# One accumulator and one staging buffer in place of two, in the output matmuls of two feed-forward stages

**Profile.** One profiled execution on the slowest core, in us unless ns is written; L12 is line 12 of the kernel. 1 busy time (PEld: TensorE's weight loads), 2 busy tenths in 40 slices (PEclk: granted clock), 3 DMA queues, 4 the chain that ended last, 5 costly groups with the idle time before them and its releaser, 6 DMA issues.

```text
span 3121.2 us, 31197 instructions; the slowest of 8 cores (3106.4 to 3121.2 us)
## 1 busy us (share of the span) xinstructions
PE 2305.6 (74%) x11290; PEld 1082.0 (35%) x11290; DVE 942.4 (30%) x1837; ACT 513.3 (16%) x782; POOL 147.4 (5%) x282
## 2 busy tenths in 40 slices
PE   0477777712899899502299988999889998999864
PEld 0233333311444344201144433444344443444331
DVE  0244444466100500355323311332113321233133
ACT  0233333300220130000011111111111111111110
POOL 2000000000000000000000011000100001000000
PEclk9999999999999999855599999999999999999987
DMA  9300000010253252130022233122332223222342
GB/s 219 69 1 1 1 1 1 1 41 0 48 87 64 46 94 56 26 108 0 1 48 48 41 51 65 34 48 41 57 59 41 41 48 55 54 48 35 51 98 74
DMA packets 49813, 148.15 MB, mean 47 GB/s; under 512 B 4936, under 2 KB 7664, under 8 KB 47616
## 3 DMA queue, kind: packets, MB, share of 16 engines
q0 software_dynamic: 39808, 115.49, 21.3%
q1 hardware_dynamic: 9856, 30.66, 3.1%
HBM read 248.96 MB, written 8.42 MB: 82 GB/s over the span
## 4 chain that ended last, share of the span: by engine, by line
PE 67%; DVE 14%; ACT 6%; issue 6%; DMA 4%; SPq 3%; DVEq 1%; ACTq 0%; POOL 0%; POOLq 0%
PE ob L651 14%; PE hg L586 14%; PE hu L586 14%; PE hb L466 7%; PE hb L437 7%; DVE x0s L129 4%; PE ps L330 3%; ACT strb L139 3%; PE ppv L273 3%; DVE bn L129 3%; SPq L147 3%; ACT osb L139 2%; DVE strb L132 2%; DVE attnh L132 1%; PE ptm L293 1%
## 5 line engine op out<-in xcount | busy, mean ns | idle before, releaser
L586 PE MATMUL hg<-ubf,w1T 128*128 128x512 bf16 x2048 | 485.5, 380 | 17.6 <-DMA w1T<-w1tt 11.0
L651 PE MATMUL ob<-a,w2t 128*128 128x512 bf16 x2048 | 467.3, 385 | 38.5 <-ACT osb L139 26.8
L586 PE MATMUL hu<-ubf,w1T 128*128 128x512 bf16 x2048 | 483.9, 379 | 0.0
L129 DVE TENSOR_TENSOR x0s<-pbf,x0s 128x1024 f32<-128x1024 bf16 x80 | 97.9, 1224 | 945.8 <-PE pbf L683 514.6
L651 PEld LDWEIGHTS ob<-a,w2t 128*128 128x128 bf16 x2048 | 197.6, 99 | 281.9 <-issue 68.2
L586 PEld LDWEIGHTS hg<-ubf,w1T 128*128 128x128 bf16 x2048 | 200.2, 98 | 260.9 <-issue 22.0
L129 DVE TENSOR_TENSOR sg<-sg,crep 128x512 bf16<-128x512 bf16 x256 | 108.8, 425 | 596.4 <-ACT sg L139 575.8
L586 PEld LDWEIGHTS hu<-ubf,w1T 128*128 128x128 bf16 x2048 | 200.5, 98 | 242.0 <-issue 0.5
L139 ACT ACTIVATE sg<-hg 128x512 bf16<-128x512 f32 x256 | 152.9, 597 | 739.6 <-PE hu L586 739.6
L139 ACT ACTIVATE strb<-ps 128x640 bf16<-128x640 f32 (+4 forms) x320 | 187.5, 598 | 327.6 <-PE ps L330 327.6
L437 PE MATMUL hb<-ybf,w1buf 128*128 128x512 bf16 x1024 | 225.4, 383 | 13.3 <-ACT hsb L139 11.9
(11 more groups left out here) (64 smaller groups left out, 940.9 us busy)
## 6 DMA issues: line engine op xcount, KB each, us to landing
w1T<-w1tt POOLq DMA_DIRECT2D x64, 512.0 KB, 5.0
w2t<-w2tt POOLq DMA_DIRECT2D x128, 256.0 KB, 4.6
w1buf<-W1p POOLq DMA_DIRECT2D x32, 512.0 KB, 5.4
w2buf<-W2p POOLq DMA_DIRECT2D x16, 1024.0 KB, 9.6
x0s<-x SPq DMA_DIRECT2D x1, 8192.0 KB, 52.8
x0r<-x SPq DMA_DIRECT2D x1, 8192.0 KB, 29.5
out<-x0s SPq DMA_DIRECT2D x2, 4096.0 KB, 14.0
x0tm<-x0p POOLq DMA_DIRECT2D x20, 260.0 KB, 40.5
```

Of the source, the lines that this page charges most:

```text
L129: return self.vmark(getattr(self.nc.vector, name)(*args, **kw))
L586: ins = nc.tensor.matmul(hps[:], bass.AP(self.w1T, slot2 * 2048 + kc * 256 + hu * 128, [[2 * 2048, 128], [1, 128]]), self.ubf[:, kc, 512 * ...
L651: ins = nc.tensor.matmul(obp[:, (512 * nb if dsl == 0 else 0): (512 * nb if dsl == 0 else 0) + 512], self.w2t[:, dsl, eidx, 128 * jc:128 * ...
```

**Timings so far.**

| what | value |
| --- | --- |
| time, median of 2 runs | 3219.48 us (3210.05 to 3228.91) |
| the profiled execution, its own time | 3122.6 us |
| its span on the slowest core | 3121.2 us |
| spans of the 8 cores | 3106.4 to 3121.2 us |
| mean granted TensorE clock of the cores | 0.944 to 0.946 |
| PE busy | 2305.6 us (74%) |
| DVE busy | 942.4 us (30%) |
| ACT busy | 513.3 us (16%) |
| chain that ended last, share of PE | 67% |
| of it the MoE's second matmul (ob, L651) | 14% |
| of it the dense FFN's second matmul (hb, L466) | 7% |
| w2t load (256 KB), issue to landing | 4.6 us |

**Task.**

```python
# x: 2 x 8192 tokens of 1024
y = layernorm(x + sliding_attn(x, x, x, 256), g1, c1)     # 16 heads
z = layernorm(y + relu(y @ W1 + b1) @ W2 + b2, g2, c2)    # W1: 1024 x 4096
u = layernorm(x + z)
# MoE: 8 experts, top 2
logits = u @ Wg.T + bg
combine = normalised top-2 weights of softmax(logits)
for e in range(8):
    gate, up = split(u @ w1[e].T)                          # w1[e]: 2048 x 1024
    acc += combine[e] * ((silu(gate) * up) @ w2[e].T)      # w2[e]: 1024 x 1024
out = layernorm(u + acc)
```

**Modification.** The MoE's output matmul always accumulates in the full-width `ob` (`obs[0]`), in every unit, and copies it out with one 1024-wide activation. `ob2` stays allocated and is no longer used. In the dense FFN `ffsb` has one slot; ScalarE waits for the transposes of the unit before (`flip_mark[dc_g - 1]`) where it waited for those of the unit before that.

```diff
@@ phase_ffn
-                if dc_g >= 2:
-                    self.wait("scalar", self.sT, flip_mark[dc_g - 2])
+                if dc_g >= 1:
+                    self.wait("scalar", self.sT, flip_mark[dc_g - 1])
                 ev2_mark[dc_g] = self.sop_nw("activation", 
-                    self.ffsb[:, dslot, :], fb[:, 0:1024], AF.Identity,
+                    self.ffsb[:, 0, :], fb[:, 0:1024], AF.Identity,
                     bias=self.b2c[:, dc:dc + 1], scale=1.0)
...
-                        self.ffsb[:, dslot, 128 * tl:128 * tl + 128], self.idb[:])
+                        self.ffsb[:, 0, 128 * tl:128 * tl + 128], self.idb[:])
@@ phase_moe
-                    self.wait("tensor", self.sS, ob_user.get(dsl, 0))
-                    obp = self.obs[dsl]
+                    self.wait("tensor", self.sS, ob_user.get(0, 0))
+                    obp = self.obs[0]
                     for nb in range(2):
                         first = True
                         for eidx in range(2):
                             for jc in range(FC):
                                 ins = nc.tensor.matmul(
-                                    obp[:, (512 * nb if dsl == 0 else 0):
-                                        (512 * nb if dsl == 0 else 0) + 512],
+                                    obp[:, 512 * nb:512 * nb + 512],
...
-                        if dsl == 1 and nb == 0:
-                            om0 = self.tmark(ins)
-                            self.wait("scalar", self.sT, om0)
-                            self.wait("scalar", self.sT, oflip_prev)
-                            oev0 = self.sop_nw("activation",
-                                self.osb[:, 0:512], obp[:, 0:512],
-                                AF.Copy, bias=0.0, scale=1.0)
-                            self.wait("tensor", self.sS, oev0)
                     om = self.tmark(ins)
                     w2t_user[dsl] = om
                     self.wait("scalar", self.sT, om)
                     self.wait("scalar", self.sT, oflip_prev)
-                    if dsl == 0:
-                        oev = self.sop_nw("activation",
-                            self.osb[:], obp[:, 0:1024], AF.Copy, bias=0.0, scale=1.0)
-                    else:
-                        oev = self.sop_nw("activation",
-                            self.osb[:, 512:1024], obp[:, 0:512],
-                            AF.Copy, bias=0.0, scale=1.0)
-                    ob_user[dsl] = oev
+                    oev = self.sop_nw("activation",
+                        self.osb[:], obp[:, 0:1024], AF.Copy, bias=0.0, scale=1.0)
+                    ob_user[0] = oev
                     self.wait("tensor", self.sS, oev)
@@ build
-            self.ffsb = r2("ffsb", [128, 2, 1024], BF16)
+            self.ffsb = r2("ffsb", [128, 1, 1024], BF16)
```

**Forecast.** TensorE was taken to set the end of the MoE's second matmul, running units one after another with waits for ScalarE's copies. 3219.5 us less 20 us (32 odd units), with 0 us in the dense FFN, gave 3199 us, range 3165 to 3222.

**After the run.** Run time stayed within half a per cent, down by 0.48%.

| | before | after |
| --- | --- | --- |
| median time | 3219.48 us (10 runs) | 3107.77 us (11 runs) |
| fastest run | 3121.02 us | 3105.30 us |
| profiled execution, its own time | 3122.6 us | 3107.36 us |
| span of the slowest core | 3121.2 us | 3105.9 us |
| mean granted clock of the cores | 0.944 to 0.946 | 0.943 to 0.945 |

The ratio of after to before is 0.9952, with a 95% interval of 0.9939 to 0.9966; of 3122 us that is 15 us. The two medians are not to be compared with each other: six of the ten runs of before, the first two among them, and two of the eleven of after were slowed by a lower clock, and the ratio leaves such runs out. Put on the time that the prediction started from, the ratio gives 0.9952 x 3219.48 = 3204 us.

The account below looks back on a forecast made before the run.

Parts of the forecast that it names:

- a second filling and draining of the array: MoE second matmul, odd units: running the matmuls in two stretches costs 0.16 us of the 0.75 us removed per unit.
- the wait ahead of the transposes grows: MoE second matmul: every unit becomes an even unit, 8.89 us with one wait of 1.38 us before its transposes.
- the sum: Whole kernel: 3219.5 us less 20 us from the MoE's odd units and 0 us from the dense FFN, 3199 us.
- The second accumulator bought no overlap that could be lost: MoE second matmul: TensorE waited for each copy before its transposes and the next unit's matmuls anyway, so nothing is lost.
- 0 us in the dense FFN: Dense FFN, single staging buffer: the added wait on the previous unit's transposes is always met, costing 0 us.
- the gain of one unit: MoE second matmul: each of 32 odd units gets 0.6 to 0.65 us shorter, about 20 us in all.
- The strongest rival: MoE w2 loads: shorter odd units cause 32 more TensorE waits of 1.9 us, +61 - 20 us, 3260 us; slower: chance 0.01.

**Why the prediction was right, and what it sized too high.**

The prediction had the direction, the place and the mechanism right. It forecast 3199 us, 20 us less than the 3219.5 us that it started from. Measured was a ratio of 0.9952 (0.9939 to 0.9966), 15 us of 3122, which on the prediction's start is 3204 us.

**The main cause.** In the MoE's second matmul, every other unit had a PSUM accumulator of half the width, so that TensorE stopped halfway for 0.84 us until ScalarE had emptied it, and its matmuls, in two stretches in place of one, took 0.16 us more. The prediction put the 0.16 us down to a second filling and draining of the array; the traces show the time (3.62 + 3.61 against 7.07 us) and not its cause. With the wide accumulator in every unit the stop is gone. It is shown by putting it back: with one wide accumulator and the halfway wait restored, the kernel took 1.0001 times the time of before (0.9992 to 1.0011), its odd units the 9.46 us of before. With the MoE part of the change alone the ratio was 0.9956 (0.9944 to 0.9969), so nothing measurable came from elsewhere.

**That the wait ahead of the transposes grows was in the sum, and held.** The sum priced the new odd unit as an even one, with its longer wait. The single 1024-wide copy takes 1.02 us where the last 512-wide one took 0.60, and TensorE's wait for it is 1.38 us where it was 0.95. So of the 1.00 us that a halfway stop costs, 0.43 us came back at the end of the unit: the odd unit went from 9.46 to 8.89 us. With two 512-wide copies and no stop between them the odd unit took 8.46 us and the kernel 0.9916 (0.9902 to 0.9930), which shows the two terms apart.

The Trainium skill says in Perfetto Trace Analysis, Optimizing Scalar/DVE Operations: "If Scalar/Vector aren't saturated, but are causing bubbles on other engines, breaking up instructions may allow work to be completed sooner." The traces agree, with 1.38 against 0.95 us, but they also show the other half of it: broken up with a wait of TensorE between the pieces, as before the change, it cost more than it gave.

**"The second accumulator bought no overlap that could be lost" held.** TensorE waits for each copy before the unit's transposes, and these stand ahead of the next unit's matmuls, so by the time a second accumulator could be filled the first is empty. The kernel with one accumulator and the halfway wait restored, at 1.0001 times the time of before, bears this out.

**"0 us in the dense FFN" held.** With the single staging slot alone the ratio was 1.0005 (0.9994 to 1.0016), and the 16 waits for the copy came to 23.4 us with either number of slots. The added wait is for transposes that TensorE has to finish before it starts the matmuls whose end the copy waits for anyway.

**The term that was too high was the gain of one unit.** It was taken as 0.6 to 0.65 us, between what an odd unit of 9.64 us and one of 9.46 us would give. The 9.46 us one was the rule (195 of 256 took 9.46 or 9.47 us) and the 9.64 us one, which had a wait of 1.12 us in place of 0.95, an exception. 9.46 - 8.89 = 0.57 us times 32 gives 18.2 us, and the pairs of experts without a disturbance bear it out: 146.26 us before and 141.68 after, four times 4.58 us.

**What the sum left out altogether gave some 3.5 us back.** The MoE stage became 14.8 us shorter as a mean of the cores, not 18.3 us. Each core begins a pair's output matmuls four times, 32 entries in a trace. In 18 of them, in place of 5, the first unit ran part of its time at the lower clock (granted clock 0.82, matmuls of 8.75 us in place of 7.07), 2.7 us a core. And the one wait for a w2 tile in the last pair grew from 2.56 to 3.52 us. These two are read from one trace of each kernel, and no run tests them by themselves. The strongest rival, in which shorter units would have left 32 more w2 loads too late, did not come: each core still has one such wait.

**What to carry to other kernels.**

Before giving an accumulator a second buffer, look at what the engine does next in its own order: if it has to wait for the copy anyway (here for the transposes), the second buffer is worth nothing, and the PSUM is better spent on a width that lets a unit run through without a stop. A stop within a unit costs the copy with the handovers to it and back (0.84 us here, around a copy of 0.60 us) and what the matmuls lose by running in two stretches (0.16 us), and it can be priced from one unit in the timeline. The wide copy that replaces two narrow ones takes some of that gain away (0.43 us of 1.00 us), unless the first half is copied behind the matmuls of the second. Price a repeated unit by many of its occurrences: one outlier that pulled the estimate up was worth a tenth of this forecast.

**What the runs showed of the hardware that was not expected.**

The slow first units went with the kernels whose units are shorter. Of the 32 entries in a trace there were 5 with a slow first unit (8.4 us or more of matmuls in place of 7.07) in each of the three kernels with odd units of 9.46 us (before, the dense FFN part alone, and the halfway wait restored), 18 and 16 in the two with 8.89 us (the whole change and its MoE part alone), and 12 in the one with 8.46 us (two copies, no wait between them). The wait of TensorE ahead of them was nearly the same in all (2.28 us, 2.6 to 2.9 in the last pair), and so is the stretch of gate and up matmuls before it (some 223 us of a pair). What stands right ahead doesn't decide it alone: the entry of the first pair, which no shorter output unit precedes, was slow on one core of eight or on none in every kernel. In the kernel before, core 0, the entry of its first pair was such a one (the row above it is the stretch before):

```profile
core 0: us, PE busy (x) PEld busy (x) DVE busy (x) ACT busy (x) POOL busy (x), PEclk, DMA share, GB/s
1785.00:1795.50 10.50, 8.37 (x39) 3.63 (x37) 3.48 (x7) 1.79 (x3) 0.00 (x0) 1.00 0.01 2
1795.50:1805.00 9.50, 8.75 (x32) 3.50 (x32) 0.00 (x1) 0.50 (x1) 0.00 (x0) 0.82 0.00 0
```

and these are the 15 steady units, each with a wait of 1.38 us, that follow a first unit of the changed kernel, core 1:

```profile
core 1: us, PE busy (x) PEld busy (x) DVE busy (x) ACT busy (x) POOL busy (x), PEclk, DMA share, GB/s
1808.34:1941.24 132.90, 112.26 (x595) 52.20 (x593) 18.37 (x15) 15.36 (x15) 15.38 (x29) 1.00 0.40 68
```

So a wait of 2.28 us may or may not be followed by the lower clock, and what decides it these traces don't show. After longer waits it was the rule. In the last pair the matmuls behind TensorE's wait of 12.8 us for ScalarE were slow in all 48 cases (eight cores, six kernels), and those behind the wait for the w2 tile, of 1.6 to 6.7 us, in 44 of 48, in the kernel before as in the others.

On TensorE: Matmul & The Clock Gate, section A second HAM failure mode: psum-queue depth-cycling, the Trainium skill tells of a kernel in which TensorE "micro-idles between MM groups frequently enough that HAM oscillates", HAM being the name of what sets the clock. The short repeated waits here don't do that: the granted clock stayed at 1.00 through steady units with a wait of 1.38 us in each, and where it fell at an entry, a single wait of over 2 us stood ahead.
